# A change to the order of the first loads and sums of a GNN layer on one core

### What does this kernel compute?

```python
h = jnp.maximum(_layernorm(x, axis=-1), 0.0)          # x: 4096 x 256, f32
support = jnp.concatenate((adj @ h, adj, L0_gnn_x), axis=1)   # adj: 4096 x 4096
return x + support @ L0_gnn_weight + L0_gnn_bias      # weight: 256+4096+256 rows, 256 columns
```

### What was edited?

W3 is loaded by the sync queue and the first half of xg's first block by ScalarE's queue; x(1) is loaded ahead of w2(0). GpSimd makes W3's low part. The first half of chunk 0 is summed before the second transpose (as before) and the second half after it, ahead of the second projection. `sum_half` multiplies with the high parts of its two blocks first and then with the low parts, each behind a wait of its own. ScalarE's and VectorE's orders in the first two pairs are rearranged.

```diff
--- before.py
+++ after.py
@@ -121,9 +121,9 @@
                 sp.dma_start(raw[:, c % RAW], src).then_inc(raw_loaded[c % RAW], 16)
 
             load_x(0)
-            sp.dma_start(raw[:, 0, 0:HALF], xg[0, :, 0:HALF]).then_inc(xg_half_loaded, 16)
+            sp.dma_start(w3raw[:], w3).then_inc(w3_loaded, 16)
+            load_x(1)
             load_w2(0)
-            load_x(1)
             sp.dma_start(raw[:, 0, HALF:], xg[0, :, HALF:]).then_inc(raw_loaded[0], 16)
             load_chunk(1)
             load_x(2)
@@ -177,6 +177,9 @@
             def load_res(p):
                 pool.dma_start(res[:, p % 2], xt[p]).then_inc(res_loaded[p % 2], 16)
 
+            pool.wait_ge(w3H_ready, 1)
+            nc.gpsimd.tensor_tensor(V[:, :, PAIRS, 1, :], w3raw[:], V[:, :, PAIRS, 0, :].bitcast(f32), ALU.subtract)\
+                .then_inc(w3L_ready, 1)
             for s in range(PAIRS):
                 invert_root(s)
                 if s == 4:
@@ -195,7 +198,7 @@
         @block.scalar
         def _(act):
             act.dma_start(w1raw[:], w1).then_inc(w1_loaded, 16)
-            act.dma_start(w3raw[:], w3).then_inc(w3_loaded, 16)
+            act.dma_start(raw[:, 0, 0:HALF], xg[0, :, 0:HALF]).then_inc(xg_half_loaded, 16)
             act.wait_ge(eps_ready, 1)
             nc.scalar.activation(warm[:], eps[:], ACT.Sqrt, bias=eps[:]).then_inc(warmed, 1)
 
@@ -236,11 +239,11 @@
             nc.scalar.activation(V[:, :, PAIRS, 0, :], w3raw[:], ACT.Copy).then_inc(w3H_ready, 1)
             h_high(0)
             xg_high(0)
+            v_high(0)
             deviation(1)
             xg_high(1)
-            v_high(0)
+            a_high(1)
             h_high(1)
-            a_high(1)
             deviation(2)
             deviation(3)
             for t in range(PAIRS):
@@ -332,22 +335,19 @@
             centre(0)
             dve.wait_ge(w1H_ready, 1)
             nc.vector.tensor_tensor(w1L[:], w1raw[:], w1H[:].bitcast(f32), ALU.subtract).then_inc(w1L_ready, 1)
+            h_low(0)
             invert(0)
-            dve.wait_ge(w3H_ready, 1)
-            nc.vector.tensor_tensor(V[:, :, PAIRS, 1, :], w3raw[:], V[:, :, PAIRS, 0, :].bitcast(f32), ALU.subtract)\
-                .then_inc(w3L_ready, 1)
-            h_low(0)
             xg_low(0)
+            v_full(0)
             moments(1)
+            v_low(0)
             centre(1)
+            xg_low(1)
             invert(1)
-            v_full(0)
-            xg_low(1)
-            v_low(0)
+            a_low(1)
             h_low(1)
             moments(2)
             centre(2)
-            a_low(1)
             v_full(1)
             invert(2)
             moments(3)
@@ -385,11 +385,22 @@
                 return nc.tensor.matmul(acc[:, bank], V[:, kh, i, 0, n], low, start=False, stop=last)
 
             def sum_half(c, kh):
+
+                i = pair_of(c)
+                pe.wait_ge(aH_ready, 2 * c + kh + 1)
+                for g in range(2):
+                    for nh in range(2):
+                        n = slice(nh * P, nh * P + P)
+                        bank, high = (pass_of(c) % 2) * 4 + g * 2 + nh, aH[:, c % HL, 2 * kh + g]
+                        nc.tensor.matmul(acc[:, bank], V[:, kh, i, 0, n], high, start=c % STEPS == 0 and kh == 0,
+                                         stop=False)
+                        nc.tensor.matmul(acc[:, bank], V[:, kh, i, 1, n], high, start=False, stop=False)
                 pe.wait_ge(aL_ready, 2 * c + kh + 1)
                 for g in range(2):
                     for nh in range(2):
-                        last = product(c, (pass_of(c) % 2) * 4 + g * 2 + nh, kh, nh, 2 * kh + g,
-                                       c % STEPS == 0 and kh == 0, False)
+                        n = slice(nh * P, nh * P + P)
+                        last = nc.tensor.matmul(acc[:, (pass_of(c) % 2) * 4 + g * 2 + nh], V[:, kh, i, 0, n],
+                                                aL[:, c % HL, 2 * kh + g], start=False, stop=False)
                 if kh == 1:
                     last.then_inc(summed, 4)
 
@@ -437,8 +448,8 @@
             pe.wait_ge(w3L_ready, 1)
             sum_half(0, 0)
             transpose(1)
+            sum_half(0, 1)
             project(1)
-            sum_half(0, 1)
             for t in range(PAIRS):
                 if t + 2 < PAIRS:
                     transpose(t + 2)
```

### Where does the old version spend its time?

The page is one execution under the profiler, slowest core; times in us unless marked ns, Lnnn a source line. Parts: engine busy times, 40 slices in busy tenths (PEclk is TensorE's granted clock), DMA queues, the critical chain, the costliest instruction groups (busy, mean ns, idle before and its releaser), DMA issues.

```text
span 418.6 us, 4749 instructions
## 1 busy us (share of the span) xinstructions
PE 408.6 (98%) x1916; PEld 341.3 (82%) x1916; DVE 225.5 (54%) x264; ACT 152.4 (36%) x121; POOL 25.2 (6%) x110
## 2 busy tenths in 40 slices
PE   5899999999999999999999999999999999999996
PEld 5788888888888888888888888888888888888885
DVE  3898878788666633344445544433336444444422
ACT  4445253442525333333333333333333333333310
POOL 2231121211100100000000100000000000000000
PEclk9899999999999999999999999999999999999999
DMA  8989468564426975545555956555555855555002
GB/s 267 409 307 382 168 244 310 192 259 142 187 100 252 355 297 183 192 179 186 186 193 195 376 219 203 200 202 200 189 183 184 283 189 192 194 196 200 0 2 100
DMA packets 16471, 88.92 MB, mean 212 GB/s; under 512 B 1857, under 2 KB 1857, under 8 KB 6977
## 3 DMA queue, kind: packets, MB, share of 16 engines
q1 hardware_dynamic: 15120, 80.75, 53.2%
q0 software_dynamic: 1040, 7.34, 4.4%
q10 hardware_dynamic: 288, 0.52, 0.4%
HBM read 84.41 MB, written 4.19 MB: 212 GB/s over the span
## 4 chain that ended last, share of the span: by engine, by line
PE 95%; DVE 2%; DMA 2%; issue 1%; ACT 0%; ACTq 0%; DVEq 0%
PE acc L383 29%; PE acc L385 29%; PE acc L384 29%; PE acc L426 2%; PE acc L427 2%; PE acc L428 2%; DMA w3raw<-w 2%; PE acc L412 1%; DVE hL L300 0%; DVE bn L275 0%; DVE vf L312 0%; DVE res L327 0%; DVE V L337 0%; ACT V L236 0%; DVE xc L290 0%
## 5 line engine op out<-in xcount | busy, mean ns | idle before, releaser
L263 DVE TENSOR_TENSOR aL<-raw,aH 128x2048 fp32r<-128x2048 f32 x67 | 153.5, 2292 | 153.5 <-ACT aH L206 153.5
L383 PE MATMUL acc<-aH,V 128*128 128x512 f32 x544 | 214.1, 394 | 0.0
L384 PE MATMUL acc<-aH,V 128*128 128x512 f32 x544 | 212.5, 391 | 0.0
L385 PE MATMUL acc<-aL,V 128*128 128x512 f32 x544 | 212.5, 391 | 0.0
L206 ACT ACTIVATE aH<-raw 128x2048 fp32r<-128x2048 f32 x67 | 128.2, 1914 | 174.7 <-PE acc L385 174.7
L385 PEld LDWEIGHTS acc<-aL,V 128*128 128x128 f32 x544 | 102.4, 188 | 22.1
L384 PEld LDWEIGHTS acc<-aH,V 128*128 128x128 f32 x544 | 102.6, 189 | 20.4
L383 PEld LDWEIGHTS acc<-aH,V 128*128 128x128 f32 x544 | 102.6, 189 | 20.4
L220 ACT ACTIVATE hH<-acc 128x512 fp32r<-128x512 f32 x16 | 9.5, 595 | 57.9 <-PE acc L412 57.9
L426 PE MATMUL acc<-w1H,hH 128*128 128x256 f32 x64 | 18.4, 287 | 4.7 <-DVE hL L300 4.6
L300 DVE SCALAR_TENSOR_TENSOR hL<-acc,hH 128x512 fp32r<-128x512 f32 x16 | 11.0, 690 | 18.2 <-ACT hH L220 18.2
(11 more groups left out here) (31 smaller groups left out, 81.0 us busy)
## 6 DMA issues: line engine op xcount, KB each, us to landing
raw<-adj SPq DMA_DIRECT2D x64, 1024.0 KB, 4.8
X<-xn SPq DMA_DIRECT2D x16, 256.0 KB, 6.4
w2s<-w SPq DMA_DIRECT2D x16, 256.0 KB, 3.2
res<-xt POOLq DMA_DIRECT2D x4, 1024.0 KB, 6.2
raw<-xg SPq DMA_DIRECT2D x3, 1024.0 KB, 4.9
out<-res POOLq DMA_DIRECT2D x3, 1024.0 KB, 5.1
raw<-xg SPq DMA_DIRECT2D x2, 512.0 KB, 7.1
out<-res SPq DMA_DIRECT2D x4, 256.0 KB, 2.5
```

The costliest lines, as they stand in the source:

```text
L263: nc.vector.tensor_tensor(aL[:, c % HL], raw[:, c % RAW], aH[:, c % HL].bitcast(f32), ALU.subtract)\
L383: nc.tensor.matmul(acc[:, bank], V[:, kh, i, 0, n], high, start=first, stop=False)
L384: nc.tensor.matmul(acc[:, bank], V[:, kh, i, 1, n], high, start=False, stop=False)
L385: return nc.tensor.matmul(acc[:, bank], V[:, kh, i, 0, n], low, start=False, stop=last)
```

### How long did it take before?

| what | value |
|---|---|
| time, median of 3 runs | 418.56 us (418.33 to 418.67) |
| the profiled execution: its own time | 420.35 us |
| the profiled execution: its span | 418.6 us |
| TensorE matmul busy (share of the span) | 408.6 us (98%) |
| VectorE busy | 225.5 us (54%) |
| ScalarE busy | 152.4 us (36%) |
| GpSimd busy | 25.2 us (6%) |
| TensorE busy in 0 to 9 us, 9 to 14, 14 to 20, 20 to 27 | 5.23, 4.01, 4.59, 6.93 us |
| granted TensorE clock, whole span | 0.995 |

### What was predicted before the run?

TensorE was taken to bound the kernel past the start, with VectorE's order releasing its third projection at 24.4 to 25.3 against 24.92: minus 0.5 to plus 0.4 us. Forecast 418.6 us, range 417.2 to 420.3.

### Did it help?

Change in run time: +0.51%.

The kernel after takes 420.38 us (median of 6 runs, 420.17 to 422.67), the kernel before 418.61 us (6 runs, 418.33 to 418.76). The ratio is 1.0051, 95% interval 1.0030 to 1.0072: slower. The medians lie 1.77 us apart; the ratio is one of means, which one execution of 422.67 us draws up, so the loss is put at 1.8 us here.

A forecast was written before the change was run, and what follows sets the result against it.

The forecast's parts named there:

- What decides: First 25 us: VectorE's order up to h's third low part releases the third projection; TensorE is full from there.
- The schedule of the new order: First two pairs: first projection near 8.2, rstd 10 to 11.4, chunk 1's low part 16.5 to 17.4, h's third 24.4 to 25.3.
- 24.4 to 25.3 against 24.92: minus 0.5 to plus 0.4 us: Start of h's third low part on VectorE, forecast after against the profiled before: 0.5 us sooner to 0.4 us later.
- The worth of the clock: TensorE's first projection: a 1.4 us gap should leave the clock up, worth 1.6 us more, but mostly not on the path.
- High parts first changes nothing in the full stretch: TensorE's sums: putting high parts first changes neither matmul count nor weight loads, so nothing in the full stretch.
- The strongest way to slower: TensorE waits over 2 us for h low 1 near 17 to 19.5, the clock falls, plus 1.6 us: 420.2.

### Why was the prediction wrong?

The forecast was 418.6 us with a range to 420.3; measured were 420.38 against 418.61. The high and the low part of h are made for one pair of node tiles at a time, by ScalarE and by VectorE, and TensorE's projection of that pair waits for the low one; "third" below is the third pair. All starts are those of the timeline. Point by point:

- **What decides (right).** It said that TensorE is full from the third projection on, and that the start of this projection is set by VectorE's order, ending in h's third low part. In the traces of before and after TensorE has no wait behind it. Ahead of it TensorE had little to spare in the kernel before: the last matmul and the projection start 0.43 us apart where 0.23 is the pace (23.28 and 23.71 us).
- **The schedule of the new order (right within its range).** W3's early landing, the first projection "near 8.2" (measured 8.64) behind a 1.4 us gap (1.41), xg's first low part done near 10.6 (10.59), rstd at 10 to 11.4 (11.19), chunk 1's low part at 16.5 to 17.4 (16.95), h's third low part at 24.4 to 25.3 (24.95).
- **What that was compared with (wrong, and the whole miss: the step that failed).** The step "24.4 to 25.3 against 24.92: minus 0.5 to plus 0.4 us" took 24.92 as the kernel's usual start of h's third low part. It came from an execution in which the clock had fallen to 0.73 over 9 to 14 us (and is a figure of the chain of waits, which cuts overlaps off; the timeline has 24.84). When the unchanged kernel was run again, its profiled execution had a span of 416.7 us, the clock at 1.00 and this start at 22.99, 1.85 us earlier. Against 22.99 the forecast schedule is later by 1.4 to 2.3 us, the measured one by 1.96. The sign was in the table of before: the profiled execution took 420.35 us, and the median was 418.56.
- **The worth of the clock (right size, wrong place).** The forecast called 1.6 us a gain to be had by a shorter gap, mostly off the path, as VectorE ran without a wait from 17.7 us on. The two traces of before bear the size out: of the 1.85 us between them 0.29 was there when W3's high part started, which leaves 1.56. But it was on the path: in the trace with the fall VectorE had waited 1.65 us for h's second high part until 17.12, just ahead of the stretch that was looked at, and in the one without it h's second low part starts at 15.26 with no such wait. So the 1.6 us stood in the 24.92. All six runs of before that the result rests on took 418.33 to 418.76 us, which later runs show only with the clock up, so there was nothing to win in them.
- **High parts first changes nothing in the full stretch (held).** With that edit alone the ratio was 1.0001 (0.9982 to 1.0020), so the whole loss is excluded, a cost of some tenths of a us is not.
- **The strongest way to slower (right time, other mechanism).** It gave 420.2 us by a fall of the clock behind a wait of over 2 us. That the time came out near it is luck: the wait was 1.80 us, the clock stayed at 1.00 in the profiled execution (0.999 or 1.0 in five of six), and the time came from the orders. One execution at 0.996 took 422.67 us.

**The main cause:** the new orders of the engines in the first two pairs, VectorE's and ScalarE's by the traces, put the start of h's third low part, and with it the third projection and everything behind, from 22.99 to 24.95 us, 1.96 us later in the two profiled executions with the clock up; the span went from 416.7 to 418.6, 1.9 us. The early loads and W3's low part on GpSimd do not: with these alone the kernel took 418.74 us, with the orders alone (the matmuls by high parts first among them) 421.74, with both 420.38; with high parts first alone it took what the kernel before took beside it (ratio 1.0001). VectorE had one wait of 2.03 us between w1's low part and h's third low part, now it has five of 4.17 us together, and 0.69 us less work: 4.17 - 2.03 - 0.69 = 1.45 of the 1.96 us. Another 0.18 us idle stands ahead of v of the second pair, and this work began 0.18 us later, which leaves 0.15 us in small gaps.

The waits hang together: v of the first pair now stands ahead of the second pair's moments (mean and variance) and waits 0.75 us for rstd; xg's second high part on ScalarE follows the deviation (the square root of that variance) of the second pair, and chunk 1's follows that, so VectorE waits 0.66 and 0.58 us more. In the kernel after with only the moments put back ahead of v, the three executions with the clock up took 419.09 to 419.42 us, about 1.1 below the kernel after (420.33, the median of its five). With only chunk 1 put back behind h, the two at a clock of 1.0 took 419.64 and 419.83, 0.5 to 0.7 below, but the four at 0.998 took 420.18 to 420.42, about level with it (the other four, at 0.994 and 0.995, 420.47 to 421.29). So the place of the moments and of v accounts for some 1.1 of the 1.8 us by these runs, and chunk 1's place for something between nothing and 0.7. They were not undone in one kernel, and neither TensorE's new order nor the place of the reciprocal behind h's first low part was tried alone, so how the rest divides stays open.

That the loads are worth 1.3 us with the new orders (421.60, the median of the three with the clock up, against 420.33) and nothing with the old (418.49 against 418.74) fits the traces, but no run isolates it: only in the new order does rstd's chain stand behind h's first low part, which starts at 7.89 us with the early loads and at 9.31 without them.

In the kernel after, rstd's chain starts at 8.74 us and not near 6.4, as the reciprocal stands behind h's first low part, and its operation L171 took 1.20 us beside VectorE's subtraction of 1.23 where it takes 0.19 to 0.20 us otherwise. The Trainium skill, page "SBUF — State Buffer", section "Who interferes with whom", says that a VectorE instruction with two SBUF inputs contends with a GpSimd instruction that reads SBUF, and that the port pair which they share is an exclusive lock. The trace agrees: the operation L171, started 0.08 us after the subtraction, ended at 10.64 us and the subtraction at 10.59. W3's low part took GpSimd 1.27 us and VectorE 0.69, 1.84 times; the page "GPSIMD Engine Reference" of the Trainium skill, section "3.1 Elementwise — side-by-side cycle accounting", gives a measured ratio of 1.96 for a `tensor_tensor` of 2048 f32 elements, and the trace agrees roughly.

### What carries over to other kernels?

Before a start or a wait is taken from a trace as the baseline, hold the profiled execution's own time against the median of the runs: where it lies outside their range, find the stretch that makes it long (here the granted clock, 0.73 over 5 us) and work out what the schedule is without it. When one engine's in-order work releases the bottleneck, a reordering is priced by the idle time that it opens on that engine until the last release: pulling a result ahead that TensorE doesn't need yet put VectorE behind a short GpSimd chain and ScalarE's order behind VectorE. A change that looks neutral in two traces need not be: try its parts apart. Here the loads alone took 418.74 us, and the orders cost 1.6 us on top of them.

### What did the runs show that was not expected?

- The unchanged kernel has two times, 418.20 to 418.85 and 419.88 to 420.86 us, each in 29 of 58 executions, told apart by the mean granted clock (0.998 or more, 0.996 or less). The medians of the two groups, 418.51 and 420.18, lie 1.67 us apart, which is what a fall to the lower level (1.2 GHz) costs.
- The length of TensorE's last wait does not tell whether the clock falls. It fell behind a wait of 3.23 us ending at 9.99 (granted 0.73 over 9 to 14 us), one of 2.12 us ending at 9.63 (0.66), one of 2.36 us ending at 10.05 (0.66), one of 2.44 us ending at 18.73 (0.82 over 20 to 27 us) and one of 1.97 us ending at 24.78 (0.90 over 27 to 40 us). It did not fall behind one of 2.86 us ending at 9.70 or one of 2.06 us ending at 9.14. With the early loads and the old orders none of ten executions shows the fall; the runs don't show why.
- W3 landed in time for a high part at 5.83 (twice), 6.55 or 7.25 us in the traces of four kernels with the same order of loads. The first projection moved less with it: it started at 8.80, 8.65, 8.64 and 9.14 us.
